# A Mamba scan layer: transposes sum the outputs and make six of sixteen drives

### Which function is being tuned?

```python
def step(h, inp):
    dt_t, B_t, C_t, u_t = inp
    dA = jnp.exp(dt_t[..., None] * A)                          # "fade"
    h = dA * h + (dt_t * u_t)[..., None] * B_t[:, None, :]     # second term: "drive"
    return (h, jnp.einsum('bdn,bn->bd', h, C_t))               # h * C: "seen"
h0 = jnp.zeros((B, d_inner, D_STATE), x.dtype)
_, ys = jax.lax.scan(step, h0, (dt.transpose(1, 0, 2), Bs.transpose(1, 0, 2), Cs.transpose(1, 0, 2), u.transpose(1, 0, 2)))
y = ys.transpose(1, 0, 2) + u * D_skip
return y * jax.nn.silu(z) @ W_out.T
```

### What does the change do?

1. Outputs: seen is the stationary operand of accumulating transposes, four blocks of 128 tokens for each half, so y_ps holds tokens on partitions. ScalarE copies it out as before; TensorE turns it back into pre_ps, and VectorE (no longer GpSimd) multiplies it by the gate. The last run sums as before.
2. Drives: states 2, 6, 8, 11, 13 and 15 of a run are driven by TensorE. B and dt*u are turned once for each run (tokens on partitions), ScalarE copies them out, scales turned dt*u by the turned B column (a value for each partition), in four blocks of 256 columns for each state, and TensorE transposes the result into the PSUM ring in place of the fade; the fade of such a state goes to SBUF (two buffers). GpSimd drives states 1, 4 and 10, VectorE the other seven.
3. B rows are loaded in twos (three buffers) for the ten states that need them; C rows in fours as before. The steps at which the work for the next run is done move, and the projections of finished tiles move from the last run into the runs.

```diff
-    AHEAD, BANKS, DRIVES, ROWS = 4, 3, 5, 4
+    AHEAD, BANKS, DRIVES, ROWS, B_ROWS, B_BUFFERS = 4, 3, 5, 4, 2, 3
...
-    TAKE_AT, GATE_AT, Z_TAKE_AT, SILU_AT, XDBL_AT, XDBL_TAKE_AT = ((1, 12), (0, 0)), (0, 1), 1, 2, 3, 4
-    DT_AT, SOFT_AT, OUT_AT, OUT_TAKE_AT = (4, 5), (5, 6), 7, 8
-    DTU_COPY_AT = 12
+    TAKE_AT, GATE_AT, Z_TAKE_AT, SILU_AT, XDBL_AT, XDBL_TAKE_AT = ((1, 13), (0, 1)), (1, 2), 2, 3, 4, 5
+    DT_AT, SOFT_AT, BACK_AT, OUT_AT, OUT_TAKE_AT = (5, 6), (6, 7), (7, 8), 10, 11
+    B_TURN_AT, B_TAKE_AT, DTU_TURN_AT, DTU_TAKE_AT = 9, 10, (13, 14), (14, 15)
+    DTU_COPY_AT = 13
...
-    DTU_AT, POOL_LEAD, POOL_DRIVES = (8, 9), 4, (2, 4, 9, 15)
-    GATING_AT, GATED_AT = 1, 2
-    DRIVE_AT = [(2,)] * 7 + [(2, 3)] + [(3,)] * 5 + [()] + [(2,)] * 2
-    LAG, LEAD = 2, 2
+    DTU_AT, POOL_LEAD = (9, 10), 4
+    PE_DRIVES, POOL_DRIVES = (2, 6, 8, 11, 13, 15), (1, 4, 10)
+    SPREAD = [n for n in range(NS) if n not in PE_DRIVES]
+    DVE_DRIVES = [n for n in SPREAD if n not in POOL_DRIVES]
+    SCALE_AT = {0: 2, 4: 6, 6: 8, 9: 11, 11: 13, 13: 15}
+    DRIVE_AT = {1: (3,), 4: (5, 7), 7: (9,), 9: (12,), 11: (14,), 15: (NS,)}
+    TAKE_Y_AT, GATED_AT = 2, (8, 9)
+    LAG = 3
...
+                def drive(q, n):
+                    i = turned_state(q, n)
+                    for h in range(HALVES):
+                        wait_ring(pe, q, n, h)
+                        for b in range(BLOCKS):
+                            if h == 0:
+                                pe.wait_ge(scaled_done, BLOCKS * i + b + 1)
+                            last = nc.tensor.transpose(ring_bank(q, n, h)[:, chunk(b, CH)], scaled[:, i % 2, b, chunk(h, CH)],
+                                                       const.ident[:])
+                        last.then_inc(pe_driven, 1)
...
+                def sum_turned(n, q):
...
+                    pe.wait_ge(seen_done, q * NS + n + 1)
+                    for h in range(HALVES):
+                        for b in range(BLOCKS):
+                            last = nc.tensor.matmul(y_ps[h][:, chunk(b, CH)], seen[:, n % AHEAD, h, chunk(b, CH)], const.ident[:],
+                                                    is_transpose=True, start=False, stop=(n == NS - 1 and b == BLOCKS - 1))
+                        last.then_inc(y_done, 1)
...
                 def step(n, q):
+                    if n + 1 in PE_DRIVES:
+                        drive(q, n + 1)
                     if n >= LAG:
                         sum_states(n - LAG, q)
...
+                def scale(q, n):
+
+                    i = turned_state(q, n)
+                    if n == PE_DRIVES[0]:
+                        act.wait_ge(pre_drained, FILL[q, "DTU1"] + 1)
+                    wait_past(act, pe_driven, HALVES * (i - 1))
+                    for b in range(BLOCKS):
+                        nc.scalar.activation(scaled[:, i % 2, b, :], dtu_t[:, b, :], ACT.Identity,
+                                             scale=b_t[q % 2][:, b, n:n + 1]).then_inc(scaled_done, 1)
...
+                    if n in PE_DRIVES:
...
+                            act.wait_ge(scan_done, (q - (before < 0)) * STEPS + HALVES * PE_DRIVES[before] + h + 1)
+                        out = fade_sb[:, i % 2, h, :]
+                    else:
+                        wait_ring(act, q, n, h)
+                        out = ring_bank(q, n, h)[:]
+                    nc.scalar.activation(out, dt[q % 2][:, h, :], ACT.Exp, scale=decay[:, h, n:n + 1]
                                          ).then_inc(fade_done, 1)
...
+                def gating(q, h):
+                    dve.wait_ge(gate_done, q + 1)
+                    dve.wait_ge(pre_filled, FILL[q, f"Y{h}"] + 1)
+                    nc.vector.tensor_tensor(gated[q % 2][:, h, :], pre_ps[:], gate[q % 3][:, h, :], ALU.mult
+                                            ).then_inc(pre_drained, 1)
...
-                def gating(q):
-                    pool.wait_ge(gate_done, q + 1)
-                    for h in range(HALVES):
-                        pool.wait_ge(y_taken, HALVES * q + h + 1)
-                        nc.gpsimd.tensor_tensor(gated[q % 2][:, h, :], gated[q % 2][:, h, :], gate[q % 3][:, h, :],
-                                                ALU.mult).then_inc(gated_done, 1)
```

More of the change, by code:

```diff
@@ L586, in sync @@
                         sp.wait_ge(rows_stored, 16)
-                        for g in range(2):
-                            widen(sp, b_wide, b_loaded, g, 0)
-                            widen(sp, c_wide, c_loaded, g, NS)
+                        widen_b(sp, 0, 0)
+                        widen_c(sp, 0, 0)
+                        widen_b(sp, 0, 1)
+                        widen_c(sp, 0, 1)
+                        widen_b(sp, 0, 2)
                 def pool(self, pool):
@@ L830, in build_mamba @@
         driven = part.sb("driven", [CH, DRIVES, HALVES, TILE])
+        dtu_t = part.sb("dtu_t", [CH, BLOCKS, DI])
+        b_t = [part.sb(f"b_t{v}", [CH, BLOCKS, NS]) for v in range(2)]
+        scaled = part.sb("scaled", [CH, 2, BLOCKS, DI])
+        fade_sb = part.sb("fade_sb", [CH, 2, HALVES, TILE])
         state = part.sb("state", [CH, AHEAD, HALVES, TILE])
@@ L839, in build_mamba @@
         turned_skip = part.sb("turned_skip", [CH, CH])
[L840 to L850, removed]
+        FILLS = [(0, "B"), (0, "DTU0"), (0, "DTU1"), (1, "X0"), (1, "X1")]
+        for q in range(RUNS):
+            if q + 1 < RUNS:
+                FILLS += [(q + 1, "Z0"), (q + 1, "Z1")]
+            if q >= 4 and q % 2 == 0:
+                FILLS.append(((q - 4) // 2, "PROJECT"))
+            if q + 1 < RUNS:
+                FILLS += [(q + 1, "XDBL"), (q + 1, "DT0"), (q + 1, "DT1")]
+            if q:
+                FILLS += [(q - 1, "Y0"), (q - 1, "Y1")]
+            if q + 1 < RUNS:
+                FILLS.append((q + 1, "B"))
+            if q >= 2 and q % 2 == 0:
+                FILLS.append(((q - 2) // 2, "OUT"))
+            if q >= 3 and q % 2:
+                FILLS.append(((q - 3) // 2, "VARIANCE"))
+            if q + 2 < RUNS:
+                FILLS.append((q + 2, "X0"))
+            if q + 1 < RUNS:
+                FILLS += [(q + 1, "DTU0"), (q + 1, "DTU1")]
+            if q + 2 < RUNS:
+                FILLS.append((q + 2, "X1"))
+        FILLS += [(NT - 2, "PROJECT"), (NT - 1, "OUT")]
         FILL = {key: n for n, key in enumerate(FILLS)}
@@ L857, in build_mamba, with through @@
         RING_AT = {key: n for n, key in enumerate(RING)}
+        def through(states, q, n):
+            return len(states) * q + sum(k <= n for k in states)
         def ring_bank(q, n, h):
@@ L867, in wait_ring, with wait_free, driven_of, b_row @@
                 eng.wait_ge(scan_done, q * STEPS + HALVES * n + h + 1)
[L869 to L876, removed]
+        def wait_free(eng, q, n):
+            j = through(SPREAD, q, n) - 1 - DRIVES
+            if j >= 0:
+                q, k = divmod(j, len(SPREAD))
+                eng.wait_ge(scan_done, q * STEPS + HALVES * (SPREAD[k] + 1))
+        def driven_of(q, n):
+            return driven[:, (through(SPREAD, q, n) - 1) % DRIVES]
+        def b_row(q, n):
+            k, row = divmod(SPREAD.index(n), B_ROWS)
+            g = len(SPREAD) // B_ROWS * q + k
+            return b_wide[g % B_BUFFERS][:, row, :].unsqueeze(1).to_broadcast([CH, HALVES, TILE])
+        def wait_b(eng, q, n):
+            g = len(SPREAD) // B_ROWS * q + SPREAD.index(n) // B_ROWS
+            eng.wait_ge(b_loaded[g % B_BUFFERS], 16 * (g // B_BUFFERS + 1))
+        def turned_state(q, n):
+            return through(PE_DRIVES, q, n) - 1
         with nc.Block() as block:
@@ L880, in _, with step @@
             def _(sp):
[L881 to L892, removed]
+                def step(n, q):
+                    if n in C_AT:
+                        ahead, k = C_AT[n]
+                        if q + ahead < RUNS and (q + ahead, k) > (0, 1):
+                            g = NS // ROWS * (q + ahead) + k
+                            sp.wait_ge(seen_done, ROWS * (g - 1))
+                            widen_c(sp, q + ahead, k)
+                    if n == STORE_AT and q + 1 < RUNS:
+                        store_rows(sp, q + 1)
+                        sp.wait_ge(rows_stored, 16 * (q + 2))
+                    if n in B_AT:
+                        ahead, k = B_AT[n]
+                        if q + ahead < RUNS:
+                            was, at = divmod(len(SPREAD) // B_ROWS * (q + ahead) + k - B_BUFFERS, len(SPREAD) // B_ROWS)
+                            last = SPREAD[B_ROWS * at + B_ROWS - 1]
+                            sp.wait_ge(driven_done, through(DVE_DRIVES, was, last))
+                            sp.wait_ge(pool_driven, through(POOL_DRIVES, was, last))
+                            widen_b(sp, q + ahead, k)
+                for q in range(RUNS):
+                    for n in range(NS):
+                        step(n, q)
                 clear_ended(sp)
@@ L991, in _ @@
```

(67 more changed lines are left out.)

150 lines of the change are left out of this document (101 added, 49 removed).

### Where does the old version spend its time?

The page is one execution under the profiler, slowest core; times in us unless marked ns, Lnnn a source line. Parts: engine busy times, 40 slices in busy tenths (PEclk is TensorE's granted clock), DMA queues, the critical chain, the costliest instruction groups (busy, mean ns, idle before and its releaser), DMA issues. The chain is left out here.

```text
span 2073.9 us, 23781 instructions; the slowest of 8 cores (2042.7 to 2073.9 us)
## 1 busy us (share of the span) xinstructions
PE 1834.2 (88%) x7006; PEld 834.3 (40%) x7006; DVE 1579.2 (76%) x2159; ACT 1238.9 (60%) x2370; POOL 1164.3 (56%) x815
## 2 busy tenths in 40 slices
PE   8888989898989898879899999998888898989778
PEld 3333333333333333323334444443464555555344
DVE  4899999999999999967777788885313778777341
ACT  5667777777777677533444455554105999999510
POOL 1699999999999999957700000002100566666310
PEclk9999999999999999999978899999997899999989
DMA  3444444444444444400070000000672333323065
GB/s 80 157 158 156 159 161 163 163 161 155 159 161 161 164 164 164 163 21 1 0 227 1 1 0 1 1 1 1 214 220 65 98 110 102 113 82 103 1 204 143
DMA packets 87822, 225.91 MB, mean 109 GB/s; under 512 B 16678, under 2 KB 43022, under 8 KB 69262
## 3 DMA queue, kind: packets, MB, share of 16 engines
q1 hardware_dynamic: 86170, 224.38, 32.4%
q10 hardware_dynamic: 1524, 0.02, 0.0%
HBM read 222.15 MB, written 2.23 MB: 108 GB/s over the span
## 5 line engine op out<-in xcount | busy, mean ns | idle before, releaser
L1172 DVE TENSOR_TENSOR_SCAN m_state<-m_fade_ps,m_carried,m_driven 128x512 f32<-128x512 f32 x512 | 620.6, 1264 | 24.6 <-ACT m_fade_ps L1077 24.6
L1254 POOL TENSOR_TENSOR m_seen<-m_state,m_c_wide 128x1024 f32<-128x1024 f32 x254 | 594.5, 2361 | 27.3 <-DVE m_state L1172 21.6
L951 PE MATMUL m_y_ps<-m_seen,k_ident 128*128 128x512 f32 x1024 | 494.5, 610 | 22.8 <-POOL m_seen L1254 22.4
L1077 ACT ACTIVATE m_fade_ps<-m_dt,m_decay 128x512 f32<-128x512 f32 x512 | 349.3, 689 | 240.3 <-DVE m_state L1172 238.3
L951 PEld LDWEIGHTS m_y_ps<-m_seen,k_ident 128*128 128x128 f32 x1024 | 187.8, 192 | 304.7 <-issue 212.4
L1735 ACT ACTIVATE at_weight<-at_score_ps,aq_below 128x512 f32<-128x512 f32 x256 | 175.9, 687 | 173.5 <-PE at_score_ps L1696 142.0
L1160 DVE TENSOR_TENSOR m_driven<-m_dtu_ps,m_b_wide 128x1024 f32<-128x1024 f32 x192 | 229.1, 1201 | 0.9 <-DVE m_carried L1186 0.9
L240 POOL TENSOR_TENSOR k_x<-k_x,fr_raw 128x512 f32<-128x512 f32 x8 | 12.4, 1555 | 385.7 <-DVE fr_raw L234 385.7
L1747 DVE TENSOR_TENSOR at_w_low<-at_weight,at_w_high 128x512 f16<-128x512 f32 x256 | 177.3, 693 | 8.8
L1220 POOL TENSOR_TENSOR m_driven<-m_dtu,m_b_wide 128x1024 f32<-128x1024 f32 x64 | 150.8, 2357 | 33.5 <-POOLq L274 33.5
L1745 DVE CAST at_w_high<-at_weight 128x512 f16<-128x512 f32 x256 | 109.2, 427 | 70.9 <-ACT at_weight L1735 54.5
(11 more groups left out here) (496 smaller groups left out, 3199.2 us busy)
## 6 DMA issues: line engine op xcount, KB each, us to landing
m_b_wide<-rows_dram SPq DMA_DIRECT2D x64, 1024.0 KB, 6.8
m_c_wide<-rows_dram SPq DMA_DIRECT2D x64, 1024.0 KB, 6.0
f_ring<-in_L_ffn_weight SPq DMA_DIRECT2D x92, 512.0 KB, 11.8
s_wide<-sf_rows SPq DMA_DIRECT2D x8, 1024.0 KB, 5.7
s_wide<-sb_rows SPq DMA_DIRECT2D x8, 1024.0 KB, 6.1
f_ring<-in_L_ffn_weight SPq DMA_DIRECT2D x32, 256.0 KB, 7.5
s_pairs<-sf_rows SPq DMA_DIRECT2D x16, 256.0 KB, 6.8
s_pairs<-sb_rows SPq DMA_DIRECT2D x16, 256.0 KB, 7.8
```

The lines of the kernel that those rows point to most:

```text
L951: nc.tensor.matmul(y_ps[h][:], const.ident[:], seen[:, n % AHEAD, h, :], start=False, stop=(n == NS - 1)).then_inc(y_done, 1)
L1077: nc.scalar.activation(ring_bank(q, n, h)[:], dt[q % 2][:, h, :], ACT.Exp, scale=decay[:, h, n:n + 1]).then_inc(fade_done, 1)
L1172: nc.vector.tensor_tensor_scan(state[:, n % AHEAD, h, :], ring_bank(q, n, h)[:], driven[:, s % DRIVES, h, :], carried[q % 2][:, h, n:n + 1 ...
L1254: nc.gpsimd.tensor_tensor(seen[:, n % AHEAD, :, :], state[:, n % AHEAD, :, :], c_wide[g % 2][:, s % ROWS, :].unsqueeze(1).to_broadcast([CH ...
```

### How fast was the old version?

| | |
|---|---|
| time, median of 3 runs | 2050.13 us (2047.09 to 2258.93) |
| span of the profiled execution, slowest core | 2073.9 us (its cores: 2042.7 to 2073.9) |
| PE busy | 1834.2 us (88%) |
| VectorE (DVE) busy | 1579.2 us (76%) |
| ScalarE (ACT) busy | 1238.9 us (60%) |
| GpSimd (POOL) busy | 1164.3 us (56%) |
| the stretch of the scans | about 80 to 910 us |

### What did the forecast say?

VectorE bounded the scan loop before; after, no engine forbids 47.5 us a run, and some 2 us of waiting make about 49.5. Sixteen runs at 2.1 us less give 34 us: 2050 - 34 = 2016 us, range 1980 to 2052.

### Faster or slower?

The edit cost 2.8% of the run time.

The changed kernel takes 2104.69 us (median of 4 runs, 2102.84 to 2111.76) against 2050.2 us before: ratio 1.0282, 95% interval 1.0254 to 1.0309. It is slower, by 54.5 us. The profiled execution has a span of 2109.9 us.

What follows compares the result with a forecast made beforehand.

Steps and rivals of the forecast that it cites:

- That VectorE set the loop before: Scan loop before the change: VectorE busy 194.7 of 200 us, scans and drives filling 51.6 us for 32 scans.
- The loads after: Engine loads after the change, each for 32 scans: VectorE 45.4, GpSimd 46, ScalarE 47.3, TensorE below 47 us.
- VectorE's 45.4: VectorE load for 32 scans: 50.2 us, less 6.0 for five drives, plus 1.2 for two gatings.
- A scale, taken as 0.41 us: ScalarE load for 32 scans: 24 scales of 256 columns at 0.41 us each add 9.8 us.
- I expect about 49.5, since the engines wait on each other: Scan loop: 32 scans take about 49.5 us, though no engine's load forbids 47.5 us.
- 2 us of waiting: VectorE at steps 2 and 3, without drives while ScalarE takes y, gate and Silu for 6.7 us: some 2 us lost.
- 47.5: Scan loop: the time in us for 32 scans that no engine's load forbids after the change.
- The way to the other side: ScalarE's fade-and-drive chain, transposes awaiting three banks: adds 3.5 us to 49.5, kernel 2072 us; chance of slower 0.12.

### Why was the prediction wrong?

**The outcome and its cause.** The kernel became 2.8% slower, 2104.69 us for 2050.2. VectorE had less to do but waited for 98 us in 600 us of the loop instead of 14: 9.2 us a run of 56.2 us. The main cause is that the change put VectorE's scans behind TensorE's queue. That queue works in order, and six drives a run now stand in it behind fills of the one bank pre_ps, which wait until ScalarE or VectorE has drained the last fill; ScalarE's queue, with the fades and scales in it, waits in turn for such a fill. The longest such wait, 5.57 us before state 13, ran through the output projection, for which ScalarE stood 3.90 us. With four of that projection's five matmuls and one of the later projection's two left out, every second run fell from 57.6 to 54.9 us and the kernel to a ratio of 1.0144. With the turning back of the sums left out as well it was 1.0089, a run of 53.6 us: 2.6 of the lost 3.6 us a run. Part of these gains is the clock's, but with the half clock at the same places the matmuls left out still brought an every-second run from 57.9 to 55.1 us.

The second part of the cause is TensorE's granted clock, at half for 10.5 us a run instead of 1.0. In the changed kernel, runs of the same work took 55.5 us where the clock fell to half 21 us after their start, ahead of the drive of state 8, and 53.1 where it was full there; the difference comes with a wait of 3.3 us before state 8. Such falls cost about 1.0 of the 3.6 us a run, and they cost it because scans now wait in that queue: with the drives put back the clock was at half for longer and VectorE waited for no TensorE instruction. That much is shown. Not shown is what makes the remaining 3.0 us up to state 6, of which no run took away more than 0.4; the trace has ScalarE's Silu stretch, a late fade and a late scale there, one after the other.

**That VectorE set the loop before: right.** It was busy 585.61 of 600 us and waited 14.4. A run was taken to be 51.6 us, by counting scans in 200 us; from scan to scan it is 52.6.

**The loads after: near, within 2 us.** Predicted for a run were VectorE 45.4, GpSimd 46, ScalarE 47.3 and TensorE below 47 us; measured were, scaled from the busy time of 600 us to a run of 56.2 us, 47.1, 47.2, 46.9 and 47.3. VectorE's 45.4 rested on 50.2 before, from the short run length; it is 51.3. A scale, taken as 0.41 us from another layer's 256-column instruction, took 1.70 us for four, 0.5 for one alone. TensorE came out just above its bound, at a mean clock of 0.90. No engine was full, as predicted.

**"I expect about 49.5, since the engines wait on each other": this step failed.** It added 2 us of waiting to 47.5; the runs showed 9. The 2 us were put where ScalarE does Silu. That wait exists, as part of the 3.0 us up to state 6, but 2.5 us around state 8 and the gating and 2.95 us before state 13 were not foreseen. The sum treated TensorE as a load to be compared with the others, and at full clock. Before, it could be late at no cost, as its sums had a slack of four state buffers, and VectorE never waited for it.

**The way to the other side, "a run takes 53 and the kernel 2072": the right direction, half of the mechanism, too small.** The text named ScalarE's load, with a state's fade and its scales in one queue, and transposes that wait for one of three banks, and gave this 3.5 us over 49.5. The waits came to 6.7 over 49.5. It did not name TensorE's own queue, the single bank pre_ps with its 13 or 14 fills a run, or the clock, and with three quarters of the scales left out a run still took 55.0. With a chance of 0.12 for slower, and 2052 as upper bound, it was taken too lightly: when the busiest engine's share is cut by tying three in-order queues together, the waits deserve their own term, not a remainder.

**The drives alone were a loss.** With the six drives put back and the transposed sums kept a run is 54.0 us, so the drives cost 2.2 us where their VectorE load promised a gain of several. With the drives kept and the sums as matmuls a run is 58.2 us, with TensorE busy 560 of 600 us.

**Rivals.** ScalarE's added load: with three quarters of the scales left out its busy time fell by an eighth and a run only to 55.0, in part because the half clock fell elsewhere. Scaling one to three steps ahead gave 0.8 us. The length of the transposes: with three quarters of them left out, 56.3, with the half clock grown to 16.2 us a run. The granted clock alone: it fell to half for 10.5 us a run, but with the drives put back it was half for 17.4 us and a run took 54.0, and with extra matmuls that brought it back to 0.99 a run took 58.0. The half clock lies in the chain (the transposes of one drive took 1.97 us at half clock, 1.04 at full), and its part is the 1.0 us a run above. That figure compares places of the half clock only; what this kernel would take at full clock throughout no run shows.

### What carries over to other kernels?

When work is moved off a full engine, ask not only whether the receiving engines have room, but whether one of them comes onto the path for the first time, and what stands ahead of the new work in its in-order queue and for whom that waits. A single staging bank, filled by one engine and drained by two others, joins their queues; count its fills (here from 8 a run to 13 or 14) before giving its engine a deadline. Slack of 16 to 18% on each of four engines did not cover such waits. Where the new work must be on time, read the granted clock at that place: a mean of 0.90 hid stretches of 14 us at half.

### What did the runs show of the hardware?

The granted clock of TensorE can stand at half although the engine is busy throughout. With the sums as transposes it was at 0.5 for 10.5 us a run, and for 17.4 us when no drives were between them, against 1.0 us with identity matmuls. In the changed kernel one such stretch is 475.6 to 489.3 us; TensorE was busy throughout it, after an idle time of 1.4 us that ended at 474.1:

```profile
475.60:489.30 13.70, 13.70 (x51) 10.03 (x50) 9.38 (x9) 11.33 (x20) 9.73 (x5) 0.50 0.36 124
```

The Trainium skill, in "TensorE: Matmul & The Clock Gate", Part 4: PE-mode transpose, says that a transpose does not count as busy for the clock the way a matmul does. The traces agree in direction: full clock was kept in the run with matmul sums (1.7 us at half) and regained with eight extra matmuls a run (1.5 us at half). They do not separate transposes from idle time: with three quarters of the drives' transposes left out TensorE was busy 477 of 600 us instead of 505, and the half clock grew to 16.2 us a run.

Eight fp32 transposes of 128 x 128 took 1.04 us at full clock and 1.91 to 1.97 at half, and a transpose shows as one record where an fp32 matmul shows as two.

The granted clock also stood at 0.81 in some stretches, some 160 us long on four cores of the changed kernel; their runs took up to 3 us longer. The Trainium skill's same page, Part 1, tells of a limit of 13/16 that comes with several cores of a die at dense matmuls; 0.81 is that figure; what set it off here no run shows.
